# Graph layer on one core: Newton steps for the mixer's layer norms, three loads in flight in the edge sums, softmax penalties by one subtraction

### What is the reference?

```python
# graph attention: softmax of the edge scores over the edges of one destination, then the weighted sum
amax = segment_max(alpha, dst); ex = exp(alpha - amax[dst])
attn = ex / maximum(segment_sum(ex, dst)[dst], 1e-10)
out  = segment_sum(h[src] * attn[..., None], dst) + bias
# mixer: linear attention (q, k, v already made), then two layer norms around a two-layer MLP
x1 = layer_norm(t + xn, ln1_g, ln1_b)
h  = gelu(x1 @ W1.T + b1)
mix = layer_norm(h @ W2.T + b2 + x1, ln2_g, ln2_b)     # (v - mean) * rsqrt(var + 1e-5) * g + b
x = x + out + mix
x = x + expert_layer(layernorm(x))                      # two experts of eight
```

### Which lines change?

Mixer: VectorE computes 1/sqrt(var + eps) itself by three Newton steps, and GpSimd does only gathers. Each of the Newton operations waits for the one before.

```diff
-                    stats1.hand_over(dve, Link(dve, st1_link, i, 1), r.hold, u, last, var1_s)
+                    stats1.close(dve, Link(dve, st1_link, i, 13), r.hold, u, last)
...
             def normal1(n, u, b, i):
-                if b == 0:
-                    dve.wait_ge(rstd1_s, i + 1)
...
-                    stats2.hand_over(dve, Link(dve, st2_link, i, 1), r.hold, u, last, var2_s)
+                    stats2.close(dve, Link(dve, st2_link, i, 13), r.hold, u, last)
...
             def finish(n, u, b, blocks, arrived):
                 if b == 0:
-                    dve.wait_ge(rstd2_s, blocks)
...
             def body(i, u, turn):
                 for b in range(BL):
-                    if since(i, 1) or b >= EARLY:
-                        gather(i, u, turn, b)
-                    if since(i, 1) and b == 1:
-                        close(stats2, var2_s, rstd2_s, 2 * i, i - 1, 1 - u)
-                    if b == 4 and (not isinstance(i, int) or i + 1 < NB):
-                        close(stats1, var1_s, rstd1_s, 2 * i + 1, i + 1, 1 - u)
+                    gather(i, u, turn, b)
```

```diff
-LAG = 2
+LAG = 3
...
             def body(s, u, turn):
                 g = dve.value_load(ph.g_int[0:1, bass.ds(s, 1)], min_val=0, max_val=G - 1)
+                if since(s, BEHIND):
+                    add(s - BEHIND, (u - BEHIND) % UE, node_of(s - BEHIND))
                 if since(s, 2):
                     dve.wait_ge(o_s, s - 1)
                 dve.wait_ge(landed, g + 1)
...
-                if since(s, 2):
-                    add(s - 2, (u - 2) % UE)
```

```diff
+            def spread(j):
+                act.wait_ge(dst_in[j], 16)
+                nc.scalar.activation(far[:, piece(j)], di[:, piece(j)], ACT.Copy, scale=FAR).then_inc(far_s, 1)
+
+            for b in range(PAIRS):
+                there(b, b % 2, b // 2)
+                if b % PB == PB - 1 and b > PB:
+                    spread(b // PB - 1)
+            spread(NPC - 1)
...
+            dve.wait_ge(far_s, NPC)
...
-            nc.vector.tensor_scalar(firstf[:, 0:1], firstf[:, 0:1], FAR, None, ALU.mult).then_inc(flat_s, 1)
...
-            link(nc.vector.tensor_tensor(pen[:, 0:CE + 1], di[:, 0:CE + 1], di[:, 1:CE + 2], ALU.not_equal))
-            link(nc.vector.tensor_scalar(pen[:, 0:CE + 1], pen[:, 0:CE + 1], -BIG, None, ALU.mult))
+            link(nc.vector.tensor_tensor(pen[:, 0:CE + 1], far[:, 0:CE + 1], far[:, 1:CE + 2], ALU.subtract))
```

More of the change, by code:

```diff
@@ L714, in mixer @@
     AHEAD = BL + 4
-    EARLY = 4
     LATE = {b: [] for b in range(BL)}
@@ L749, in mixer @@
         (w_in, t_s, a_s, yx_s, x1_s, xT_s, xTc_s, h_s, hT_s, y_s, o_s, gn_s, sum2_s, norm2_s, a_link, st1_link,
-         st2_link, var1_s, rstd1_s, var2_s, rstd2_s, pool_link, be1_s, ready) = (
+         st2_link, be1_s, ready) = (
              f.sem(s) for s in (
                  "w_in", "t", "a", "yx", "x1", "xT", "xTc", "h", "hT", "y", "o", "gn", "sum2", "norm2", "a_link",
-                 "st1_link", "st2_link", "var1", "rstd1", "var2", "rstd2", "pool_link", "be1",
-                 "ready"))
+                 "st1_link", "st2_link", "be1", "ready"))
         off_link, as_s = f.sem("off_link"), f.sem("as")
@@ L887, in look2 @@
                 if b == BL - 1:
-                    stats2.hand_over(dve, Link(dve, st2_link, i, 1), r.hold, u, last, var2_s)
+                    stats2.close(dve, Link(dve, st2_link, i, 13), r.hold, u, last)
             def normal2(n, u, b, blocks):
-                if b == 0:
-                    dve.wait_ge(var2_s, blocks)
                 nc.vector.scalar_tensor_tensor(o[:, u, b, :], o[:, u, b, :], stats2.mean(u, b), vec[:, 2, :],
@@ L973, in gather @@
                                                  bass.IndirectOffsetOnAxis(sring[:, k, j:j + 1], 0)).then_inc(gat[k], 16)
-            def close(stats, var_s, rstd_s, n, i, u):
-                pool.wait_ge(var_s, i + 1)
-                stats.pool_close(Link(pool, pool_link, n, 1), u, r.power, rstd_s)
             def body(i, u, turn):
                 for b in range(BL):
-                    if since(i, 1) or b >= EARLY:
-                        gather(i, u, turn, b)
-                    if since(i, 1) and b == 1:
-                        close(stats2, var2_s, rstd2_s, 2 * i, i - 1, 1 - u)
-                    if b == 4 and (not isinstance(i, int) or i + 1 < NB):
-                        close(stats1, var1_s, rstd1_s, 2 * i + 1, i + 1, 1 - u)
-            for b in range(EARLY):
-                gather(0, 0, 0, b)
-            close(stats1, var1_s, rstd1_s, 0, 0, 0)
+                    gather(i, u, turn, b)
             run(pool, NB, 2, body, tail=2)
-            close(stats2, var2_s, rstd2_s, 2 * NB - 1, NB - 1, (NB - 1) % 2)
         @block.scalar
@@ L1421, in edge_softmax @@
         dst_in = f.sems("dst_in", NPC)
-        (slot_s, head_s, turned, got, pen_s, tail_s, flat_s, link_s, rows_s, row_ps, crow_s, carry_ps, diff_s, exp_s, back_s, kept_s) = (
+        (slot_s, head_s, turned, got, pen_s, tail_s, flat_s, link_s, rows_s, row_ps, crow_s, carry_ps, diff_s, exp_s, back_s, kept_s, far_s) = (
             f.sem(s) for s in ("slot", "head", "turned", "got", "pen", "tail", "flat", "link", "rows", "row_ps", "crow", "carry_ps",
-                               "diff", "exp", "back", "kept"))
+                               "diff", "exp", "back", "kept", "far"))
         di = ex[:, 0:CE + 4].bitcast(I32)
+        far = ex[:, 0:CE + 4]
+        piece = lambda j: slice(j * PIECE, (j + 1) * PIECE + (2 if j == NPC - 1 else 0))
         block = f.block()
@@ L1473, in there @@
                 nc.scalar.copy(a[:, bass.ds(b * (2 * P), 2 * P)], p_a[:, u, 0:2 * P]).then_inc(got, 1)
-            run(act, PAIRS, 2, there)
-            act.wait_ge(flat_s, 4)
-            nc.scalar.activation(tail[:, :], di[:, 1:CE + 1], ACT.Identity, bias=firstf[:, 1:2], scale=FAR).then_inc(tail_s, 1)
+            def spread(j):
[6 more added lines that the diff above has]
+            spread(NPC - 1)
+            act.wait_ge(flat_s, 3)
+            nc.scalar.activation(tail[:, :], far[:, 1:CE + 1], ACT.Identity, bias=firstf[:, 1:2]).then_inc(tail_s, 1)
             act.wait_ge(rows_s, 4)
             for j in range(NPC):
-                nc.scalar.activation(pen[:, j * PIECE:(j + 1) * PIECE], di[:, 1 + j * PIECE:1 + (j + 1) * PIECE], ACT.Identity,
-                                     bias=firstf[:, 0:1], scale=-FAR).then_inc(head_s, 1)
+                nc.scalar.activation(pen[:, j * PIECE:(j + 1) * PIECE], far[:, 1 + j * PIECE:1 + (j + 1) * PIECE], ACT.Identity,
+                                     bias=firstf[:, 0:1], scale=-1.0).then_inc(head_s, 1)
             def keep(b, u):
@@ L1513, in _ @@
             run(dve, PAIRS, 2, rectify)
[L1514 to L1517, removed]
+            dve.wait_ge(far_s, NPC)
+            nc.vector.tensor_copy(firstf[:, 0:1], far[:, 1:2]).then_inc(flat_s, 1)
+            nc.vector.tensor_copy(firstf[:, 1:2], far[:, CE:CE + 1]).then_inc(flat_s, 1)
             dve.wait_ge(flat_s, 2)
             link(nc.vector.tensor_scalar(whole[:, :], firstf[:, 0:1], firstf[:, 1:2], -BIG, ALU.not_equal, ALU.mult))
-            nc.vector.tensor_scalar(firstf[:, 0:1], firstf[:, 0:1], FAR, None, ALU.mult).then_inc(flat_s, 1)
-            nc.vector.tensor_scalar(firstf[:, 1:2], firstf[:, 1:2], -FAR, None, ALU.mult).then_inc(flat_s, 1)
-            link(nc.vector.tensor_tensor(pen[:, 0:CE + 1], di[:, 0:CE + 1], di[:, 1:CE + 2], ALU.not_equal))
-            link(nc.vector.tensor_scalar(pen[:, 0:CE + 1], pen[:, 0:CE + 1], -BIG, None, ALU.mult))
+            nc.vector.tensor_scalar(firstf[:, 1:2], firstf[:, 1:2], -1.0, None, ALU.mult).then_inc(flat_s, 1)
+            link(nc.vector.tensor_tensor(pen[:, 0:CE + 1], far[:, 0:CE + 1], far[:, 1:CE + 2], ALU.subtract))
             dve.wait_ge(got, PAIRS)
@@ L1562, in edge_sums @@
     HT = GT // 2
+    BEHIND = 3
     with Phase(nc, "sum") as f:
@@ L1609, in _, with node_of, add @@
             nc.vector.memset(acc[:, 0:HEAD, :], 0.0).then_inc(zero_s, 1)
-            def add(s, u):
+            def node_of(s):
+                return dve.value_load(ph.w_int[0:1, bass.ds(s, 1)], min_val=0, max_val=NW - 1)
+            def add(s, u, w):
                 dve.wait_ge(zero_s, 1 + min(s + 1, PARTS) if isinstance(s, int) else 1 + PARTS)
-                w = dve.value_load(ph.w_int[0:1, bass.ds(s, 1)], min_val=0, max_val=NW - 1)
                 dve.wait_ge(o_s, s + 1)
@@ L1632, in body @@
                     nc.vector.memset(acc[:, a:a + PART, :], 0.0).then_inc(zero_s, 1)
-                if since(s, 2):
-                    add(s - 2, (u - 2) % UE)
             run(dve, STEPS, UE, body, times=3)
-            for s in (STEPS - 2, STEPS - 1):
-                add(s, s % UE)
+            for s in range(STEPS - BEHIND, STEPS):
+                add(s, s % UE, node_of(s))
         @block.scalar
@@ L2175 @@
```

(2 more changed lines are left out.)

### What does the profiler show before the change?

One profiled execution on the slowest core, in us unless ns is written; L12 is line 12 of the kernel. 1 busy time (PEld: TensorE's weight loads), 2 busy tenths in 40 slices (PEclk: granted clock), 3 DMA queues, 4 the chain that ended last, 5 costly groups with the idle time before them and its releaser, 6 DMA issues. The chain is left out here.

```text
span 4835.4 us, 97233 instructions
## 1 busy us (share of the span) xinstructions
PE 3897.6 (81%) x19784; PEld 2727.6 (56%) x19784; DVE 3488.7 (72%) x7561; ACT 2342.0 (48%) x6579; POOL 2819.2 (58%) x3260
## 2 busy tenths in 40 slices
PE   5997766757777777778877267899999978799999
PEld 4886555533333333434443135666666657688887
DVE  5665777778888888888888876667777775344554
ACT  2332222235565555655555356667777755222222
POOL 3554677767676767676766037777666665122222
PEclk8998788879998888888898579999999985899999
DMA  4666688779898989898988136666666544111111
GB/s 163 232 214 231 237 295 293 267 253 315 288 314 273 320 271 309 281 308 278 316 282 277 53 116 204 207 204 203 196 187 180 177 141 150 54 39 39 38 35 37
DMA packets 449765, 1000.75 MB, mean 207 GB/s; under 512 B 84834, under 2 KB 294046, under 8 KB 449094
## 3 DMA queue, kind: packets, MB, share of 16 engines
q1 hardware_dynamic: 373602, 785.22, 48.6%
q0 software_dynamic: 75312, 212.14, 15.0%
q10 hardware_dynamic: 564, 0.26, 0.0%
HBM read 670.18 MB, written 327.22 MB: 206 GB/s over the span
## 5 line engine op out<-in xcount | busy, mean ns | idle before, releaser
L1215 POOL DMA_INDIRECT edge_ex<-d_h,score_sring x1225 | 1170.2, 955 | 474.0 <-issue 448.6
L1689 PE MATMUL sum_p_o<-sum_x,sum_mm 128*128 128x264 f32 x3936 | 998.4, 397 | 118.4 <-DVE sum_x L1628 64.7
L1674 POOL TENSOR_SCALAR sum_mm<-all_jrow,sum_local 128x128 f32<-128x128 f32 x984 | 780.3, 803 | 519.0 <-ACT sum_local L1646 516.2
L1381 PE MATMUL score_p_hd<-score_hw,score_mt 128*128 128x264 bf16 x4704 | 769.2, 307 | 235.3 <-ACT score_pr L1314 225.2
L1689 PEld LDWEIGHTS sum_p_o<-sum_x,sum_mm 128*128 128x128 f32 x3936 | 708.5, 190 | 408.3 <-issue 309.7
L1628 DVE TENSOR_TENSOR sum_x<-sum_hg,edge_ex 128x1024 f32 x492 | 604.0, 1228 | 318.2 <-issue 167.5
L1240 DVE TENSOR_TENSOR score_pr<-score_rel,score_p_hd 128x512 f32<-128x512 f32 x980 | 669.3, 683 | 147.5 <-PE score_p_hd L1381 53.3
L1381 PEld LDWEIGHTS score_p_hd<-score_hw,score_mt 128*128 128x128 bf16 x4704 | 436.8, 105 | 539.7 <-issue 253.9
L1308 ACT ACTIVATE score_rel<-score_p_enc 128x512 f32<-128x512 f32 x980 | 585.4, 599 | 194.3 <-PE score_p_enc L1370 192.2
L1247 DVE TENSOR_REDUCE score_red<-score_pr 128x16 f32<-128x528 f32 x784 | 544.6, 695 | 0.0
L1370 PE MATMUL score_p_enc<-score_ew,score_ea 36*128 36x256 bf16 x1960 | 415.0, 295 | 115.2 <-DVE score_mt L1232 56.2
(11 more groups left out here) (267 smaller groups left out, 5650.3 us busy)
## 6 DMA issues: line engine op xcount, KB each, us to landing
sum_hg<-d_g SPq DMA_DIRECT2D x392, 528.0 KB, 4.3
d_g<-edge_ex SPq DMA_DIRECT2D x217, 924.0 KB, 13.2
score_hw<-d_hw SPq DMA_DIRECT2D x392, 198.0 KB
score_dl<-d_loc SPq DMA_DIRECT2D x98, 320.0 KB
edge_ex<-d_h,score_sring POOLq DMA_INDIRECT x1225
d_hw<-node_hsp SPq DMA_DIRECT2D x14, 1386.0 KB, 7.6
score_hwx<-d_hw SPq DMA_DIRECT2D x98, 198.0 KB
node_x<-in_x SPq DMA_DIRECT2D x16, 896.0 KB, 5.9
```

What stands on the lines that cost most here:

```text
L1215: nc.gpsimd.indirect_dma_start(hg[:, k, j, :], None, t["d_h"][:, :], bass.IndirectOffsetOnAxis(sring[:, k, j:j + 1], 0)).then_inc(gat[k], 16)
L1381: last = nc.tensor.matmul(p_hd[:, v, k, 0:CX], mt[:, z, e:e + P], table, start=(part == 0), stop=(part == 2))
L1674: last = nc.gpsimd.tensor_scalar(mm[:, u, k, :], r.jrow[:, :], local[:, u, k:k + 1], None, ALU.is_equal)
L1689: last = nc.tensor.matmul(p_o[:, u, 0:CX], mm[:, u, k, :], x[:, u % 2, k, :], start=(k == 0), stop=(k == GT - 1))
```

### What were the times without the change?

| | |
|---|---|
| time, median of 3 | 4830.65 us (4825.8 to 4833.54) |
| the profiled execution's own time, and its span | 4836.66 us, 4835.4 us |
| busy share over the span | PE 81%, DVE 72%, POOL 58%, PEld 56%, ACT 48% |
| mixer, 500 to 900 us: busy of 400 us | PE 279.3, DVE 297.4, POOL 303.7, ACT 88.0 |
| its TensorE clock, DMA share, GB/s | 0.82, 0.80 to 0.82, 275 to 287 |
| softmax, 2700 to 2800 us: busy of 100 us | DVE 97.0, ACT 37.0, PE 15.3 |
| edge sums, 2950 to 3100 us: PE busy, DMA share | 125.5 of 150 us, 0.69 |
| edge sums, 3550 to 3700 us: PE busy, DMA share | 142.5 of 150 us, 0.62 |

### What happened to the run time?

Change in run time: -0.36%.

The changed kernel takes 4816.03 us (median of 7, 4806.96 to 4819.01) against 4833.54 us (median of 7) before: ratio 0.9964, 95% interval 0.995 to 0.9977. It is faster by 0.36%, 17.5 us, and not by the forecast 75 us.

A forecast was written before the change was run, and what follows sets the result against it. The prediction took VectorE to set the mixer's pace and TensorE to limit the edge sums. Gains of 43 (mixer) + 35 (sums) - 3 (softmax) = 75 us gave 4756 us, in 8 of 10 cases between 4718 and 4800 us.

The forecast's parts named there:

- 35 us less: Edge sums: gain forecast from a third load in flight, as TensorE waits early in the stage for loads.
- 112.5 us of VectorE's waits for GpSimd: Mixer: 69.4 + 43.1 us in which VectorE waits for GpSimd's power, a wait the change removes.
- 60 us of Newton operations: Mixer: 28 chains of eleven linked small operations put on VectorE, about 2.2 us each, about 60 us together.
- kept 43 us: Mixer: gain forecast, taken from the 50 us left after the added chains of small operations.
- without a gap: Mixer: VectorE sets the pace and runs with no idle time except 112.5 us of waits for GpSimd.
- The 7 us that the forecast took off for DMA and clock: Mixer: 50 us cut to 43, as DMA share 0.8 and TensorE's clock 0.82 may not fit all bytes sooner.
- A loss of 3 us: Softmax: about 3 us lost on balance, the saved multiplication set against ScalarE's conversions.
- two costs that the forecast named without a size: Softmax: ScalarE's conversions interrupt its copies, and the last conversion lies ahead of the subtraction; neither was given a time.
- The saved multiplication: Softmax: VectorE no longer does one multiplication, 3.4 us less.
- a third load in flight should remove most of the early part: Edge sums: of VectorE's 150.2 us waits for landings 64.7 reach TensorE; most of the early part goes, 35 us.
- stays in effect the same: Edge sums: the order of additions and products on VectorE was taken as in effect unchanged; no time put on it.
- A lower clock had been feared: Mixer: with TensorE's clock at 0.82 and DMA share 0.8, the gain was taken as 43 us instead of 50.

### Why was the prediction wrong?

**The main cause.** The forecast was 75 us less, the measured 17.5 us. The miss is the edge sums: 35 us less were forecast and 24.1 us more came, while mixer and softmax together came within 6 us of the forecast. In the changed kernel, which keeps three loads in flight, SyncE tells VectorE that a group has landed only after it has waited for the last product of the group before it and has issued the next load. So VectorE's next product waits for SyncE and not for data. When only the wait ahead of a load was moved one group earlier, to the last user of the buffer, the sums fell from 1127.2 to 1078.4 us and the kernel took 4760.6 us beside 4824.65 us before.

**The mixer: right in mechanism, 6 us short in size.** The forecast took 112.5 us of VectorE's waits for GpSimd away, put 60 us of Newton operations in their place and kept 43 us. Over the whole mixer the waits before were 69.4 + 51.8 = 121.2 us, as the window of the forecast ended ahead of the last one; besides them VectorE had some 20 us of shorter gaps, so "without a gap" was not quite so. The Newton operations of the kernel after, by VectorE's groups in the mixer (busy us, mean ns, idle before):

```profile
L371 DVE SCALAR_TENSOR_TENSOR mix_one_tmp<-mix_one_tmp 128x7 f32<-128x7 f32 x42 | 7.3, 174 | 1.4
L371 DVE SCALAR_TENSOR_TENSOR mix_two_tmp<-mix_two_tmp 128x7 f32<-128x7 f32 x42 | 7.3, 173 | 2.3 <-DVE mix_two_tmp L370 1.0
L370 DVE TENSOR_TENSOR mix_two_tmp<-mix_two_rstd 128x7 f32<-128x7 f32 x42 | 7.1, 169 | 1.4
L372 DVE SCALAR_TENSOR_TENSOR mix_two_rstd<-mix_two_tmp,mix_two_rstd 128x7 f32<-128x7 f32 x42 | 7.0, 167 | 1.4
L370 DVE TENSOR_TENSOR mix_one_tmp<-mix_one_rstd 128x7 f32<-128x7 f32 x42 | 7.0, 167 | 1.4
L372 DVE SCALAR_TENSOR_TENSOR mix_one_rstd<-mix_one_tmp,mix_one_rstd 128x7 f32<-128x7 f32 x42 | 7.0, 167 | 1.4
L367 DVE TENSOR_SCALAR mix_one_tmp<-mix_one_mv 128x7 f32<-128x7 f32 x14 | 3.4, 246 | 0.5
...
L367 DVE TENSOR_SCALAR mix_two_tmp<-mix_two_mv 128x7 f32<-128x7 f32 x14 | 2.9, 206 | 0.5
...
L368 DVE TENSOR_SCALAR mix_two_rstd<-mix_two_tmp 128x7 int32<-128x7 int32 x14 | 2.6, 189 | 0.5
L368 DVE TENSOR_SCALAR mix_one_rstd<-mix_one_tmp 128x7 int32<-128x7 int32 x14 | 2.4, 171 | 0.5
```

They sum to 54.0 us busy and 11.3 us idle. 121.2 - 65.3 - 7.1 us, the last being a gap that no wait explains, is 48.8 us; the stage gave 49.4. The 7 us that the forecast took off for DMA and clock were not lost: between 500 and 900 us the DMA share went from 0.81 to 0.86 and TensorE's granted clock from 0.82 to 0.87 on average. With mixer and softmax changed alone the kernel took 4792.1 us beside 4824.65 us.

**The softmax: right within 1 us.** A loss of 3 us was forecast and 4.1 us measured. Behind it stand two costs that the forecast named without a size: ScalarE's conversions lengthen the first part from 35.7 to 39.3 us, and not one conversion but two stand between the last copy and the subtraction, for which VectorE waits 4.4 us. The saved multiplication is 3.4 us. 3.6 + 4.4 - 3.4 is 4.6 us; some 0.3 us of it came back in a shorter wait for the first load of the sums. ScalarE's conversion and VectorE's wait for it in the timeline of the kernel after:

```profile
2645.92 3.29 ACT L1460 ACTIVATE edge_ex<-edge_ex 128x1792 f32<-128x1792 int32 x2
2649.23 0.15 DVE L1506 COPY soft_firstf<-edge_ex 128x1 f32<-128x1 f32 x1 [4.37 <-ACT edge_ex L1460]
```

**The edge sums: the step that failed.** The forecast put 35 us less on the stage, and 24.1 us more came. Its step was "a third load in flight should remove most of the early part", with nothing put on the order in which SyncE waits and tells. About the loads the step holds: with the wait one group earlier, three loads instead of two took the sums from 1106.0 to 1078.4 us, 27.6 us. What the step left out is where SyncE tells of a landing. Ahead of load g, whose buffer held group g-4, the loop of the change first tells of g-3, then waits for the products up to those of g-3, then issues load g, and tells of g-2 only in its next turn. In the steady part the loads had landed before SyncE asked (it waited for a landing 4 times in 392), and VectorE waited for the word: the mean distance of products rose from 2.135 to 2.264 us. The early part gained (2.669 to 2.530 us in the first 60 products) and the some 370 behind the first 120 lost more. With either order of the addition, three loads in flight cost 12 to 13 us against two. With the earlier wait and the addition put back behind the product the sums took 1066.5 us, 36.6 us under the kernel before. So there were some 35 us to be had in this stage, but they needed an edit that the change did not make and the old order that it gave up.

**The forecast also took it that the order of additions and products "stays in effect the same": wrong by 5 to 12 us.** It does stay the same for the semaphores, but not for VectorE's instruction stream. With the addition ahead, both register loads lie between a product and its addition, which starts 1.66 us after the product where it had started 1.14 us after it; the next product then follows at once. With the earlier wait in both, the distance is 2.114 us against 2.087 us (medians), and the sums took 1078.4 us against 1066.5 us. The profile puts VectorE's gap ahead of the addition down to TensorE (176.7 us), which can't be so: the addition needs step s-3, and the product ahead of it had already waited for that. What the register loads cost is shown by their lines in the kernel after (ns min/median/max), line 1612 the load of the group's number ahead of a product and line 1601 that of the node tile's number ahead of an addition:

```profile
L1612 DVEq FUSED_REGOPS  x932: 57/190/190, 2772.7 to 3907.1; - x187
L1612 DVEq TENSOR_LOAD <-edge_g_int x492: 299/307/331, 2772.3 to 3906.8; - x164
```

```profile
L1601 DVEq FUSED_REGOPS  x612: 53/190/190, 2788.0 to 3911.4; - x153
L1601 DVEq TENSOR_LOAD <-edge_w_int x492: 297/305/327, 2787.7 to 3911.1; - x164
```

The 27 ns have a likely place in the traces, though no run changed it alone: the instruction in VectorE's queue that waits for semaphores ahead of the addition takes 50 ns with the addition ahead of the product and 21 ns with it behind (medians of 491, in the two kernels with the earlier wait). Why is open.

Of the 24.1 us, then, 12.3 are the third load under the late wait (sums of 1114.9 us with two loads, 1127.2 with three), 5.0 the order (1109.9 and 1114.9 us with two loads), and 6.8 came with the sums' program unchanged, most of it in the turn of the loop, 40 times 0.11 us; its cause is open.

### What carries over to other kernels?

When a loop waits for landings and issues loads in one queue, look at what stands between a landing and its announcement: more loads in flight move the announcement behind the wait for a free buffer, and if that wait asks for one group more than the buffer's last user, the issue of a load enters the chain between two products. The sign of it here was a wait row that names the queue and not the DMA: 38.1 us, with only 8.1 us of the queue's own waits for DMA. With the addition behind the product, where nothing else covers the wait, the two rows were 280.6 and 8.4 us. Before an order is called "the same", count the register loads between two operations as work of that engine: they are not in its busy time.

### What did the runs show of the hardware?

A register load of VectorE took 0.30 us and the register operations behind it 0.19 us (medians), so two of them take about 1.0 us of a step of 2.1 us although VectorE's busy time late in the sums is only 110 of 150 us. In the kernel with the earlier wait and the addition behind the product, VectorE's queue had from the 241st to the 480th product no gap over 0.23 us between its instructions, and 98 of 100 were under 0.09 us: the queue's own instructions fill the step. In the changed kernel the longest of these gaps was 0.45 us, ahead of the instruction that waits for SyncE's word. The Trainium skill, "DMA: Bandwidth & Descriptors", section "Latency and other measured facts", gives a `tensor_load` a floor of about 600 ns. The trace of the kernel after has 297 ns as the shortest of 492 and the measurement decides; with the register operations and the check behind it, such a load spans 0.59 us from start to end.

The turn of VectorE's loop in the sums took 2.57 us in the kernel before and 2.68 us with the very same loop behind a changed mixer and softmax. And the mixer of the changed kernel was granted a higher clock on average between 500 and 900 us, 0.87 instead of 0.82, and 0.86 or 0.87 in all seven kernels with that mixer. The records have only the full level (2.4 GHz) and half of it (1.2 GHz); in that stretch TensorE was busy for 296.4 us instead of 279.3. A lower clock had been feared.
